# Two node stages of a graph kernel rewritten: one without GpSimd, one unrolled with its steps overlapped

### What does this kernel compute?

```python
x = layernorm(x + gat2(x, src, dst))          # two attention layers, 6250 nodes x 256, 100000 edges sorted by dst
# relation layer on the result h:
loop = where(in_degree > 0, h @ loop_weight, h @ evolve_loop_weight)
alpha = exp(leaky_relu(h[src] @ w_src + h[dst] @ w_dst + rel_emb[etype] @ w_rel))
agg = segment_sum((h[src] + rel_emb[etype]) @ weight_neighbor * alpha, dst)
out = layernorm(h + relu(agg) + loop)
```

### Which lines change?

In the stage behind the second attention loop the input comes in seven pieces, VectorE adds the bias in place of GpSimd, and the norm moves from VectorE to ScalarE as one scale and bias. The turned blocks are no longer stored. The relation loop loads the plain block instead, turns it on TensorE, and ScalarE copies it out of PSUM. The relation product moves ahead of the loop. The last stage becomes one unrolled pipeline: TensorE turns pieces of the sums without a copy of ScalarE before, ReLU and addition are one operation of VectorE, ScalarE copies half of the turned pieces, and statistics, norms and stores go turn by turn behind the projection. Of the old last stage, which is removed, only the kernel above shows the lines.

```diff
-            acc = relation_layer(k, ctx)
-            relation_epilogue(k, acc)
+            relation_epilogue(k, *relation_layer(k, ctx))
...
-                sp.dma_start(b2[:, :], k.a["L0_gnn_b2"].partition_broadcast(P)).then_inc(s_in, 16)
-                half = NFULL // 2
-                sp.dma_start(x[:, 0:half, :], k.a["x"][0:half * P, :].rearrange("(b p) d -> p b d", p=P)).then_inc(s_in, 16)
-                sp.dma_start(hs[:, :, :], k.h2_d[0:SELFB * P, 0:D].rearrange("(b p) d -> p b d", p=P)).then_inc(s_h, 16)
-                sp.dma_start(x[:, half:NFULL, :], k.a["x"][half * P:NFULL * P, :].rearrange("(b p) d -> p b d", p=P)).then_inc(s_in, 16)
+                for i in range(NODE_TURNS):
+                    lo, hi = i * NODE_U, min((i + 1) * NODE_U, NFULL)
+                    sp.dma_start(x[:, lo:hi, :], k.a["x"][lo * P:hi * P, :].rearrange("(b p) d -> p b d", p=P)).then_inc(s_in[i], 16)
+                    if i == 0:
+                        sp.dma_start(b2[:, :], k.a["L0_gnn_b2"].partition_broadcast(P)).then_inc(s_b2, 16)
+                        sp.dma_start(hs[:, :, :], k.h2_d[0:SELFB * P, 0:D].rearrange("(b p) d -> p b d", p=P)).then_inc(s_h, 16)
                 sp.wait_ge(s_zero, 1)
-                sp.dma_start(x[0:NLAST, NFULL, :], k.a["x"][NFULL * P:N, :]).then_inc(s_in, 16)
+                sp.dma_start(x[0:NLAST, NFULL, :], k.a["x"][NFULL * P:N, :]).then_inc(s_in[NODE_TURNS - 1], 16)
                 for n in range(NB):
                     u = n % NODE_U
-                    sp.wait_ge(s_xt, n + 1)
+                    sp.wait_ge(s_sc, 2 * n + 1)
...
+                        sp.dma_start(rows_of(k.x1_d, row), xin[:, u, :]).then_inc(s_st[u], 16)
...
-                pool.wait_ge(s_zero, 1)
-                pool.wait_ge(s_in, 16 * 4)
-                for i in range(NODE_TURNS):
-                    o = x[:, i * NODE_U:(i + 1) * NODE_U, :]
-                    nc.gpsimd.tensor_tensor(o, o, b2[:, :].unsqueeze(1).to_broadcast([P, NODE_U, D]), ALU.add).then_inc(s_b2, 1)
...
+                def factors(i):
+                    lo, hi = i * NODE_U, (i + 1) * NODE_U
+                    dve.wait_ge(s_var, i + 1)
+                    dve.wait_ge(s_root, i + 1)
+                    link(v.reciprocal(rstd[:, lo:hi], rstd[:, lo:hi]))
+                    v.scalar_tensor_tensor(out=mean[:, lo:hi], in0=mean[:, lo:hi], scalar=-1.0, in1=rstd[:, lo:hi],
+                                           op0=ALU.mult, op1=ALU.mult).then_inc(s_fac, 1)
 
                 def finish(i):
 
                     lo, hi = i * NODE_U, (i + 1) * NODE_U
-                    dve.wait_ge(s_b2, i + 1)
+                    dve.wait_ge(s_in[i], 32 if hi == NB else 16)
+                    link(v.tensor_tensor(x[:, lo:hi, :], x[:, lo:hi, :], b2[:, :].unsqueeze(1).to_broadcast([P, NODE_U, D]), ALU.add))
                     for n in range(lo, hi):
                         link(v.scalar_tensor_tensor(out=x[:, n, :], in0=acc[:, n, 0:D], scalar=loops.coef[:, 0, n:n + 1],
                                                     in1=x[:, n, :], op0=ALU.mult, op1=ALU.add))
...
                             link(v.scalar_tensor_tensor(out=x[:, n, :], in0=hs[:, n, :], scalar=loops.fs[:, 0, n:n + 1],
                                                         in1=x[:, n, :], op0=ALU.mult, op1=ALU.add))
                         link(v.bn_stats(stats[:, n, :], x[:, n, :]))
+                        if n == lo + 1 and i:
+                            factors(i - 1)
                     variance(k, link, stats, mean, rstd, lo, hi).then_inc(s_var, 1)
 
-                finish(0)
                 for i in range(NODE_TURNS):
-                    lo, hi = i * NODE_U, (i + 1) * NODE_U
-                    if i + 1 < NODE_TURNS:
-                        finish(i + 1)
-                    dve.wait_ge(s_var, i + 1)
-                    dve.wait_ge(s_root, i + 1)
-                    link(v.reciprocal(rstd[:, lo:hi], rstd[:, lo:hi]))
-                    for n in range(lo, hi):
-                        u = n % NODE_U
-                        after(dve, s_tp, n - NODE_U + 1)
-                        after(dve, s_st[u], 16 * (n // NODE_U))
-                        v.tensor_scalar(xin[:, u, 0:D], x[:, n, :], mean[:, n:n + 1], rstd[:, n:n + 1],
-                                        ALU.subtract, ALU.mult).then_inc(s_x, 1)
+                    finish(i)
+                factors(NODE_TURNS - 1)
...
+                def norm(n):
+                    u = n % NODE_U
+                    act.wait_ge(s_fac, n // NODE_U + 1)
+                    after(act, s_st[u], 16 * (n // NODE_U))
+                    nc.scalar.activation(xin[:, u, 0:D], x[:, n, :], ACT.Identity, scale=rstd[:, n:n + 1],
+                                         bias=mean[:, n:n + 1]).then_inc(s_x, 1)
+
+                def copy(n):
+                    act.wait_ge(s_tp, n + 1)
+                    after(act, s_mm, n - 1)
+                    nc.scalar.activation(xt[n % 2][:, :, :], tps[n % 2][:, :, :], ACT.Copy).then_inc(s_xt, 1)
+
                 def scores(n):
                     act.wait_ge(s_mm, n + 1)
                     nc.scalar.activation(xin[:, n % NODE_U, D:D + 1], ops[n % 2][:, 0:1], ACT.Copy).then_inc(s_sc, 1)
                     nc.scalar.activation(k.node_s[:, HEADS, n:n + 1], ops[n % 2][:, 1:2], ACT.Copy).then_inc(s_sc, 1)
 
-                root(0)
-                for n in range(NB):
-                    if n % NODE_U == 0 and n // NODE_U + 1 < NODE_TURNS:
-                        root(n // NODE_U + 1)
-                    act.wait_ge(s_tp, n + 1)
-                    after(act, s_mm, n - 3)
-                    after(act, s_xst[n % 4], 16 * (n // 4))
-                    nc.scalar.activation(xt[n % 4][:, :, :], tps[n % 2][:, :, :], ACT.Copy).then_inc(s_xt, 1)
-                    if n:
-                        scores(n - 1)
-                scores(NB - 1)
+                for n in range(NB + 2):
+                    if n < NB:
+                        if n % NODE_U == 0:
+                            root(n // NODE_U)
+                        norm(n)
+                    if 1 <= n <= NB:
+                        copy(n - 1)
+                    if n >= 2:
+                        scores(n - 2)
...
-                def turned(i):
-                    after(sp, s_msg, 2 * i)
-                    sp.dma_start(xt[:, :, :].rearrange("p c n -> p (c n)"), rows_of(k.xt_d, i)).then_inc(s_xt, 16)
+                def load(i):
+                    after(sp, s_tt, i)
+                    sp.dma_start(x1[:, :], rows_of(k.x1_d, i)[:, 0:D]).then_inc(s_x1, 16)
...
+                sp.dma_start(wn[:, :, :], k.a["L1_gnn_weight_neighbor"].rearrange("(c p) n -> p c n", p=P)).then_inc(s_rin, 16)
+                sp.wait_ge(s_rzero, 1)
+                sp.dma_start(rel[:, 0, :], k.a["L1_gnn_rel_emb"][0:P, :]).then_inc(s_rin, 16)
+                sp.dma_start(rel[0:REL - P, 1, :], k.a["L1_gnn_rel_emb"][P:REL, :]).then_inc(s_rin, 16)
...
-                        if u == 10:
+                        if u == 6:
+                            act.wait_ge(s_tt, i + 1)
+                            after(act, s_msg, 2 * i)
+                            settled(act, k.passed)
+                            nc.scalar.activation(xt[:, :, :], turned_ps[:, 0:2, :], ACT.Copy).then_inc(s_xt, 1)
+                        if u == 12:
...
+                dve.wait_ge(s_rt, 1)
+                nc.vector.tensor_copy(relt[:, :, :], turned_ps[:, :, :]).then_inc(s_rc, 1)
+                dve.wait_ge(s_wr, 1)
+                nc.vector.tensor_copy(wr[:, :, :].rearrange("p r d -> p (r d)"),
+                                      turned_ps[:, :, :].rearrange("p q n -> p (q n)")).then_inc(s_wrc, 1)
...
+                pe.wait_ge(s_rin, 48)
+                for r in range(2):
+                    for c in range(2):
+                        last = nc.tensor.transpose(turned_ps[:, 2 * c + r, :], rel[:, r, c * P:(c + 1) * P], k.ident[:, :])
+                last.then_inc(s_rt, 1)
+                pe.wait_ge(s_rc, 1)
+                for r in range(2):
+                    for c in range(2):
+                        last = nc.tensor.matmul(turned_ps[:, 2 * r:2 * r + 2, :].rearrange("p q n -> p (q n)"), relt[:, 2 * c + r, :], wn[:, c, :],
+                                                start=(c == 0), stop=(c == 1))
+                last.then_inc(s_wr, 1)
+                pe.wait_ge(s_wrc, 1)
                 pe.wait_ge(s_zero, 3)
...
-                        if u <= 3:
-                            m, c = u // 2, u % 2
-                            if u == 0:
+                        if u == 0:
+                            pe.wait_ge(s_x1, 16 * (i + 1))
+                            after(pe, s_xt, i)
+                            for c in range(2):
+                                last = nc.tensor.transpose(turned_ps[:, c, :], x1[:, c * P:(c + 1) * P], k.ident[:, :])
+                            last.then_inc(s_tt, 1)
```

(171 more changed lines are left out.)

84 lines of the change are left out of this document (14 added, 70 removed).

### What does the profiler show before the change?

The page is one execution under the profiler, slowest core; times in us unless marked ns, Lnnn a source line. Parts: engine busy times, 40 slices in busy tenths (PEclk is TensorE's granted clock), DMA queues, the critical chain, the costliest instruction groups (busy, mean ns, idle before and its releaser), DMA issues. The chain is left out here.

```text
span 3894.8 us, 79602 instructions
## 1 busy us (share of the span) xinstructions
PE 2807.7 (72%) x12098; PEld 1697.1 (44%) x12099; DVE 2794.8 (72%) x9329; ACT 2486.0 (64%) x7509; POOL 2452.2 (63%) x2521
## 2 busy tenths in 40 slices
PE   4656777777777458877778877357888888888874
PEld 1434444444444335545455545243333333333364
DVE  3477777777777846777767766576888888888845
ACT  0267778877878446677767776326666666666622
POOL 0177777777775057777777777306777777777700
PEclk9777677777778766676876786757999999999987
DMA  0644444444443245555555555335455554555421
GB/s 22 201 129 134 129 134 133 134 133 129 134 134 87 67 136 155 158 158 155 149 157 158 158 147 158 109 107 158 141 145 144 143 145 138 145 145 143 133 72 66
DMA packets 242983, 518.43 MB, mean 133 GB/s; under 512 B 66247, under 2 KB 135061, under 8 KB 242789
## 3 DMA queue, kind: packets, MB, share of 16 engines
q0 software_dynamic: 119808, 329.87, 31.2%
q1 hardware_dynamic: 115925, 180.20, 14.2%
q10 hardware_dynamic: 7056, 6.53, 0.5%
HBM read 476.02 MB, written 40.37 MB: 133 GB/s over the span
## 5 line engine op out<-in xcount | busy, mean ns | idle before, releaser
L934 POOL DMA_INDIRECT ring<-h_rows,idx x1664 | 1618.5, 973 | 797.5 <-issue 386.9
L1235 PE MATMUL sum<-ring,hot 128*128 128x264 f32 (+1 forms) x3328 | 1421.2, 556 | 31.0 <-issue 5.5
L1008 ACT ACTIVATE ring<-ring 128x64 f32<-128x64 f32 (+1 forms) x4160 | 1182.8, 364 | 0.1
L1714 POOL DMA_INDIRECT rows<-x_rows,idx x832 | 796.6, 958 | 363.6 <-issue 185.0
L1057 DVE TENSOR_TENSOR acc<-acc,sum 128x264 f32 (+1 forms) x1664 | 703.5, 423 | 435.0 <-PE sum L1235 409.3
L1905 PE MATMUL sum<-rows,hot 128*128 128x458 f32 x1664 | 801.7, 584 | 175.5 <-DVE hot L1818 148.9
L1235 PEld LDWEIGHTS sum<-ring,hot 128*128 128x128 f32 x3328 | 764.7, 262 | 216.4 <-issue 51.7
L1035 DVE TENSOR_SCALAR hot<-iota_row,dst_step 128x128 f32<-128x128 f32 x1664 | 503.7, 303 | 124.5 <-PE sum L1235 74.7
L1827 DVE TENSOR_TENSOR acc<-acc,sum 128x458 f32 x832 | 522.4, 628 | 35.3 <-DVE acc L1827 22.0
L1905 PEld LDWEIGHTS sum<-rows,hot 128*128 128x128 f32 x1664 | 261.9, 189 | 482.4 <-DVE hot L1818 356.0
L1732 ACT ACTIVATE distance<-iota_row,et_step 128x200 f32<-128x200 f32 x832 | 374.3, 450 | 28.1 <-issue 20.5
(11 more groups left out here) (285 smaller groups left out, 3080.6 us busy)
## 6 DMA issues: line engine op xcount, KB each, us to landing
dlow<-dst_local_by_step SPq DMA_DIRECT2D x156, 512.0 KB
ring<-h_rows,idx POOLq DMA_INDIRECT x1664
elow<-relation_by_step SPq DMA_DIRECT2D x52, 512.0 KB
rows<-x_rows,idx POOLq DMA_INDIRECT x832, 2.8
x_turned<-xt SPq DMA_DIRECT2D x52, 128.0 KB, 2.8
x_turned_block<-x_turned SPq DMA_DIRECT2D x52, 128.0 KB
x_and_loop_rows<-x_and_loop SPq DMA_DIRECT2D x52, 128.0 KB
h_rows<-hout ACTq DMA_DIRECT2D x49, 130.0 KB
```

The lines of the kernel that those rows point to most:

```text
L934: pool.indirect_dma_start(out=ring[:, r * U + u, 0:D + C], out_offset=None, in_=rows_d, in_offset=bass.IndirectOffsetOnAxis(ap=idx[:, r * ...
L1008: last = nc.scalar.activation(ring[:, slot, o], ring[:, slot, o], ACT.Copy, scale=ring[:, slot, D + c:D + c + 1])
L1235: nc.tensor.matmul(ps[u % 4][:, 0:W], hot[:, u, :], ring[:, r * U + u, :], start=True, stop=True).then_inc(s_mm, 1)
L1714: pool.indirect_dma_start(out=rows[:, u, 0:D + 1], out_offset=None, in_=k.x1_d, in_offset=bass.IndirectOffsetOnAxis(ap=idx[:, u:u + 1], ax ...
```

### How long did it take before?

| | us |
|---|---|
| median of 3 executions (3887.09 to 3893.7) | 3891.39 |
| the profiled execution's own time, its span | 3896.61, 3894.8 |
| stage behind the second attention loop | 2482 to 2643 |
| relation loop with its preamble | 2643 to 3709 |
| last stage | 3710 to 3895 |
| busy: TensorE, VectorE, ScalarE, GpSimd | 2807.7, 2794.8, 2486.0, 2452.2 |

### Did it help?

Run time went down by 2.5%.

| | before | after |
|---|---|---|
| median us of four executions | 3889.24 (3883.32 to 3893.7) | 3790.87 (3786.54 to 3793.31) |
| ratio, 95% interval | | 0.9747, 0.9735 to 0.9758 |
| span of the profiled execution, us | 3894.8 | 3789.4 |
| stage behind the second attention loop | 161.3 | 103.9 |
| relation loop with its preamble | 1066.3 | 1083.5 |

The stages account for 57.4 - 17.2 + 58.6 = 98.8 us, and the medians differ by 98.4. Everything ahead of the first of them is unchanged and varies by some us from run to run (it ended at 2482.2 before, 2475.7 after, 2485.7 in a later run), so stages are compared and not points in the span.

The account below looks back on a forecast made before the run. Two stages, with a long loop between them, were taken to bound the change: 58 us from the first plus 55 from the last, minus 4 for the relation product, gave 109, so 3891 - 109 = 3782 us, range 3763 to 3805.

Parts of the forecast that it names:

- First stage: Behind the second attention loop: VectorE starts with the input's first seventh, 10.6 us per turn; relation phase begins 58 us earlier.
- Last stage: Projection starts near 3712 instead of 3734, still takes about 113 us, about 14 left after it; end 55 us earlier.
- The step that failed: Relation loop: turning adds about 0.6 us to TensorE and 0.4 to ScalarE per 20 us turn; no change expected.
- the rival that the forecast named: Relation loop: TensorE and ScalarE waiting on each other cost gathers 2.3 us in each of 52 turns, 3902 us; slower 0.03.
- The relation product: Ahead of the relation loop: 3.8 us of matmuls and two copies move there and add 4 us.

### Why was the prediction right in its direction and range, and which step failed?

The prediction was 3782 us with a range of 3763 to 3805; the kernel takes 3790.87, 98.4 us less than before and not 109.

- Main cause: two node stages start their long work earlier and leave less behind it. The stage behind the second attention loop fell from 161.3 to 103.9 us (57.4, predicted 58), as VectorE no longer waits for the whole input and for GpSimd's addition (it starts 25.4 us sooner) and is no longer slowed by that addition (its first turn of seven blocks takes 17.2 us less). The last stage fell from 185.0 to 126.4 (58.6, predicted 55), as its first product no longer waits for all of its input (23.4 us sooner) and statistics, norms and stores lie beside the projection (33.5 us less after it).
- First stage: said was that VectorE starts with the first seventh of the input, needs 10.6 us a turn of seven blocks and sets the pace. It started 5.9 us into the stage, where it was 31.3, and ended the first turn 15.0 us later, where it was 32.2; a turn without self messages took 10.56. With VectorE made to wait for the whole input the stage took 20.6 us more; with GpSimd adding the bias again, in pieces, it took 10.1 more, though VectorE was spared seven additions of 2.0 us, as six of its operations took 3.6 to 4.1 us and not 0.48. The other 14.8 us came after the first turn. Before, VectorE also made the 49 norms, 17.5 us of work, and stood 15.2 us until stores had freed the buffers that they go to; the norms are now ScalarE's, and VectorE has 14.1 us of bias additions in their place. What that exchange and the turned blocks that are no longer stored are worth was not tried. Two sizes were off, against each other, and that is luck: VectorE's last variance came 86 us into the stage where 88 were said, and 18.1 us followed where 12 to 15 were.
- Last stage: said was that the projection starts when the loop ends and keeps its length, bound by TensorE, with 14 us left after it. The first product starts 1.8 us into the stage (25.2 before), a block takes 2.16 us (2.17), from the first product to the last addition it is 110.2 us (112.0), and 14.4 us are left (47.9). With statistics, norms and stores held back behind the projection the stage took 29.6 us more, and with all of its input awaited 19.1 more.
- The step that failed: the turning of a block in each turn of the relation loop was said to run beside the gathers, with no change. The stretch from the seventeenth to the last gather grew by 8.8 us, and the phase by 17.2 where 4 were said; that the last stage gained 3.6 us more than said hid part of it. It was not the added work: TensorE and ScalarE did it beside the gathers. The change shifted VectorE's rhythm against GpSimd's, so that VectorE's one-hot of the destinations (0.75 us, bf16, once a turn) began 0.27 to 0.43 us into a gather in 47 of 52 turns, mostly at 0.39, and the gather then took 1.26 us and not 0.95; before, it began within 0.03 us of a gather's start in 38 turns, which left the gather at 0.95. 48 gathers were longer than 1.1 us, and 10 before. With that operation one place earlier, and nothing else changed, that stretch fell from 1038.6 to 1025.8 us, below the 1029.8 before the change, and the kernel took 3780.6. So the rival that the forecast named, the new waits between TensorE and ScalarE, was not what slowed the loop, nor was TensorE's clock (0.95 over the phase with the slower loop, 0.94 with the faster). What the forecast left out was when, within a gather, an operation of VectorE that can hold it up begins. Which part of the change moved the rhythm was not tried.
- The relation product, moved ahead of the loop, was put at 4 us. The way to the seventeenth gather grew by 4.9, and the first gather began 0.75 later. With the product's first copy made before the clearing of the sums 1.6 of it came back, as VectorE then waited 2.02 us for TensorE ahead of the clearing, and the kernel's time did not change (3792.1).
- The last gather to the next phase takes 15.5 us and took 12.7. VectorE stands 2.86 us before its last two additions there, for which the profile shows nothing that it waited for; why stays open.

### What carries over to other kernels?

A stage between long loops is worth laying out by its first useful operation and by what is left after its busiest engine ends: here the first useful operation came 25.4 and 23.4 us sooner, and 33.5 us less were left after the projection, at the same 2.17 us a block. Where GpSimd and VectorE work at once, look at the durations of single operations of both, since a stretched one counts as busy. And when a change adds work beside a periodic loop, compare after it where the operations that can hold up the other engine start within its period: here moving one instruction by 0.3 us was worth 12.8 us in 1038.6.

### What did the runs show of the hardware that was not expected?

The gather's length depends on where VectorE's operation (128x2048 bf16, 0.75 us) starts. Starts from 0 to 0.1 us into the gather leave it at 0.95 to 0.98 us; 0.13 gives 1.01, 0.22 gives 1.10, 0.30 gives 1.17, 0.39 gives 1.26: each time the gather ends about 0.12 us after VectorE's operation does. An operation that starts ahead of a gather stretches it too: 0.09 us ahead gave 1.48, 0.12 ahead 1.45 (it ended 0.63 into the gather), 0.34 ahead 1.23 (ended 0.41 into it), so the gather ends about 0.82 us after VectorE. Begun at most 0.07 us ahead of a gather, it left it at 0.95. VectorE's operation is held up as well, but only in one part of the gather: begun 0.48, 0.54, 0.62 and 0.65 us into it, it took 0.98, 0.93, 0.84 and 0.81 us, each time ending 1.46 us after the gather's start; that gather kept 0.95, and the next took 1.01 to 1.03. Begun up to 0.45 us into a gather, or from 0.77 on, it took 0.74 to 0.76 us, but for 0.79 in the one case 0.07 us ahead of the next. One turn of the kernel before with the good phase:

```profile
3247.73 0.75 DVE L1759 TENSOR_SCALAR dhot<-dlow,iota_part 128x2048 bf16<-128x2048 bf16 x1
3247.76 0.95 POOL L1714 DMA_INDIRECT rows<-x_rows,idx  x1 [0.30 <-issue]
```

It looks as if the gather needs what the two engines share once near its start and once near 0.83 us, and as if a hold at one of these points delays it; that reading is inferred from the starts and ends alone, and it does not cover VectorE's wait between 0.48 and 0.65 us. The Trainium skill, "SBUF — State Buffer", section "SBUF: two separate sides", says that GpSimd cannot write descriptors (the commands of a DMA) while VectorE runs a 2-port perf-mode operation, and that the pair of ports is held for a whole instruction by whoever starts first. The profile does not show which mode an operation is in, but the first half agrees with the 1.26 us. As to the second, VectorE's operation was not held up by a gather that had begun 0.39 us before it, and by one that had begun 0.48 us before only for 0.23 us; here the measurement decides.
